# First attention turn: eight of 32 maxima of scores made inside the turn instead of before it

**Profile.** One profiled execution on the slowest core, in us unless ns is written; L12 is line 12 of the kernel. 1 busy time (PEld: TensorE's weight loads), 2 busy tenths in 40 slices (PEclk: granted clock), 3 DMA queues, 4 the chain that ended last, 5 costly groups with the idle time before them and its releaser, 6 DMA issues.

```text
span 603.6 us, 10736 instructions
## 1 busy us (share of the span) xinstructions
PE 564.8 (94%) x3118; PEld 313.4 (52%) x3119; DVE 370.9 (61%) x860; ACT 255.3 (42%) x519; POOL 218.0 (36%) x284
## 2 busy tenths in 40 slices
PE   4889999999999999999999999998999999999881
PEld 3443233233333333333342564668898898897560
DVE  6385676778589785888764569335444444443683
ACT  3113545664865647554668130122343443433000
POOL 6100000000110752008334643441675666767332
PEclk9966998999999999999999999998999999999997
DMA  6243126100311224112101179424555655540691
GB/s 226 42 124 104 34 56 185 36 9 13 82 36 34 92 68 101 26 28 99 44 2 45 70 287 315 131 86 126 147 167 150 181 145 159 169 125 9 267 371 59
DMA packets 42343, 67.18 MB, mean 111 GB/s; under 512 B 9291, under 2 KB 32212, under 8 KB 41948
## 3 DMA queue, kind: packets, MB, share of 16 engines
q1 hardware_dynamic: 30208, 45.62, 25.9%
q0 software_dynamic: 7680, 16.87, 8.1%
q10 hardware_dynamic: 4416, 4.20, 2.1%
HBM read 38.93 MB, written 27.51 MB: 110 GB/s over the span
## 4 chain that ended last, share of the span: by engine, by line
PE 84%; DVE 8%; issue 2%; DMA 2%; ACT 1%; SPq 1%; POOL 1%; DVEq 0%; ACTq 0%; POOLq 0%
PE ps L867 22%; PE ps L1097 11%; PE ps L880 11%; PE ps L1118 7%; PE ps L964 6%; PE ps L816 5%; PE ps L958 3%; PE ps L1083 3%; PE ps L838 3%; PE ps L825 3%; PE ps L893 2%; DVE max_q L1209 2%; PE ps L1108 2%; PE ps L802 2%; PE ps L923 1%
## 5 line engine op out<-in xcount | busy, mean ns | idle before, releaser
L1209 DVE TENSOR_REDUCE max_q<-ps 128x1 f32<-128x512 f32 x256 | 163.8, 686 | 74.1 <-PE ps L838 72.3
L695 ACT ACTIVATE probs<-ps 128x512 f32<-128x512 f32 x256 | 138.0, 596 | 103.0 <-PE ps L867 102.7
L838 PE MATMUL ps<-k_rows,q_rows 31*128 31x512 f32 x512 | 150.2, 682 | 1.7 <-DMA k_rows<-qk_raw 1.7
L867 PE MATMUL ps<-q_rows,k_rows 32*128 32x512 f32 x512 | 146.4, 651 | 0.9 <-DVE max_q L1209 0.9
L545 POOL DMA_INDIRECT results<-y_sb,dest x96 | 94.5, 984 | 65.5 <-issue 35.6
L867 PEld LDWEIGHTS ps<-q_rows,k_rows 32*128 32x128 f32 x512 | 42.0, 186 | 71.5 <-ACT probs L695 51.9
L1097 PE MATMUL ps<-up_sb,oT 128*128 x384 | 72.0, 331 | 0.9 <-issue 0.6
L880 PE MATMUL ps<-probs,v_ext 128*32 128x512 f32 x512 | 69.1, 612 | 1.1 <-ACT probs L695 1.1
L1097 PEld LDWEIGHTS ps<-up_sb,oT 128*128 128x128 f32 x384 | 62.5, 193 | 1.7 <-issue 1.6
L1118 PE MATMUL ps<-down_sb,e_hidT 96*128 x192 | 49.8, 382 | 3.8 <-ACT e_hidT L752 3.8
L498 POOL TENSOR_TENSOR rstd<-veps,mhalf 128x4 f32<-128x4 f32 x4 | 4.1, 1036 | 135.3 <-DVE veps L1291 133.5
(11 more groups left out here) (180 smaller groups left out, 696.6 us busy)
## 6 DMA issues: line engine op xcount, KB each, us to landing
xe<-dispatched SPq DMA_DIRECT2D x96, 129.0 KB, 2.1
up_sb<-results SPq DMA_DIRECT2D x16, 512.0 KB, 8.0
up_sb<-in_up SPq DMA_DIRECT2D x2, 3072.0 KB, 15.6
dispatched<-pad_rows SPq DMA_DIRECT2D x33, 129.0 KB, 4.4
down_sb<-in_down SPq DMA_DIRECT2D x1, 3072.0 KB, 32.1
x<-in_x ACTq DMA_DIRECT2D x4, 512.0 KB, 4.8
q_rows<-qk_raw SPq DMA_DIRECT2D x64, 32.0 KB, 1.9
k_rows<-qk_raw SPq DMA_DIRECT2D x64, 32.0 KB, 1.9
```

What stands on the lines that cost most here:

```text
L695: act.activation(probs[:, u % 8, :], ps[:, st_bank(t.b, g, u), :], ACT.Exp).then_inc(exp_done, 1)
L838: pe.matmul(ps[:, banks[u % len(banks)], :], q_rows[32 * i:32 * i + ONE, b % 2, g, qt * P:(qt + 1) * P], k_rows[32 * i:32 * i + ONE, b % 2 ...
L867: pe.matmul(ps[:, st_bank(b, g, n), :], k_rows[32 * i:32 * i + 32, b % 2, g, kt * P:(kt + 1) * P], q_rows[32 * i:32 * i + 32, b % 2, g, :] ...
L1209: dve.tensor_reduce(max_q[:, g % 2, qt, i:i + 1], ps[:, banks[(16 * g + n) % len(banks)], :], AXX, ALU.max).then_inc(max_done, 1)
```

**Timings so far.**

| what | value |
| --- | --- |
| median of 3 runs | 603.33 us (603.01 to 604.4) |
| the profiled execution | 605.35 us, span 603.6 us |
| TensorE busy | 564.8 us (94%) |
| VectorE busy | 370.9 us (61%) |
| ScalarE busy | 255.3 us (42%) |
| chain that ended last | TensorE 84%, VectorE 8% |
| loads of rows of queries, issue to landing | median 1.9 us, longest 3.0 us |
| granted TensorE clock, 37.2 to 49 us | 0.50 |
| granted TensorE clock, 49 to 57 us | 0.58 |
| granted TensorE clock, 57 to 81 us | 1.00 |

**Computes.**

```python
h = _layernorm(x) * (1 + ca) + sa
xq, xk = (h @ wq.T), (h @ wk.T)                      # reshaped to heads
scores = jnp.einsum('bqhd,bkhd->bhqk', xq, xk)
probs = jax.nn.softmax(scores, axis=-1)
out = jnp.einsum('bhqk,bkhd->bqhd', probs, xv).reshape(bsz, seqlen, dim)
x = x + ga * (out @ wo.T)
...
h = _layernorm(x) * (1 + cb) + sb
x = x + gb * mixture_of_experts(h)
```

**Patch.** Before the first turn 24 scores and maxima are made instead of 32, the last eight of them in three banks instead of five. The turn begins that much behind, makes two scores at each place as before, and six instead of two at places 12 and 22, four more each, which make up the eight. MAX0, MAX1 and MAX2 of the first turn move from places 0, 8 and 16 to 6, 12 and 19. MAX steps with odd numbers now stand ahead of the projections of their place in every turn.

```diff
--- before.py
+++ after.py
@@ -57,8 +57,8 @@
 
     LEAD = ("TP0", "TP1", "QK0", "QK1", "QK2", "QK3", "V0", "V1", "MAX3")
 
-    FIRST = {"MAX0": 0, "TP0": 1, "TP1": 3, "QK0": 5, "QK1": 7, "MAX1": 8, "MOD0": 9, "MOD1": 11, "V0": (13, 15),
-             "MAX2": 16, "MODT": 17, "QK2": (19, 21), "QK3": (23, 25), "MAX3": 26, "V1": (27, 29), "NT0": 30, "NT1": 31}
+    FIRST = {"TP0": 1, "TP1": 3, "QK0": 5, "MAX0": 6, "QK1": 7, "MOD0": 9, "MOD1": 11, "MAX1": 12, "V0": (13, 15),
+             "MODT": 17, "MAX2": 19, "QK2": (19, 21), "QK3": (23, 25), "MAX3": 26, "V1": (27, 29), "NT0": 30, "NT1": 31}
 
     MIDDLE = {"MAX0": 0, "QK0": 1, "WO0": 3, "WO1": 5, "QK1": (7, 9), "MAX1": 10, "V0": (11, 13), "HT0": 14, "HT1": 15,
               "MAX2": 16, "LOG": 17, "QK2": (19, 21), "QK3": 23, "MAX3": 24, "RANK": 25, "V1": (27, 29), "NT0": 30, "NT1": 31}
@@ -292,6 +292,8 @@
         PAIRS = MT // 2
         WO_G_AT = (18, 20, 22, 26)
         ONE = P // G - 1
+        AHEAD = 24
+        CATCH = (12, 22)
 
         def apart(eng):
 
@@ -323,6 +325,18 @@
         def h2_columns(s, k):
 
             return h2T[:, s, k, :] if s < B - 1 else h2T_late[:, k, :]
+
+        def scores_at(t, place):
+
+
+            if t.mod:
+                made = [AHEAD + 2 * p + 4 * sum(p > at for at in CATCH) for p in (place, place + 1)]
+                ahead = range(*made)
+            elif place < 16 or t.pre:
+                ahead = range(32 + 2 * place, 34 + 2 * place)
+            else:
+                ahead = ()
+            return [(t.b + u // 64, u // 16 % NG, u % 16) for u in ahead]
 
         def st_bank(b, g, n):
 
@@ -656,7 +670,7 @@
 
             def between(t, place):
 
-                for g in (0, 2):
+                for g in range(NG):
                     if t.at(f"MAX{g}", place):
                         negate_max(t, g)
                 for k in range(KD):
@@ -671,9 +685,6 @@
                 for c in range(4):
                     if t.at(f"QK{c}", place):
                         raw_qk(t, c)
-                for g in (1, 3):
-                    if t.at(f"MAX{g}", place):
-                        negate_max(t, g)
                 if t.next and place in (18, 20, 22, 26):
                     normalise(turn_of[t.b + 1], [(18, 20, 22, 26).index(place)])
                 if t.post:
@@ -972,7 +983,7 @@
                         values(t.b, g, place // 2 % 4 - 1)
                     elif g or t.post:
                         values(t.b if g else t.b - 1, (g - 1) % NG, TJ - 1)
-                for m in (0, 2):
+                for m in range(NG):
                     if t.at(f"MAX{m}", place):
                         turn_max(t, m)
                 for k in range(KD):
@@ -992,9 +1003,6 @@
                 for c in range(4):
                     if t.halves(f"QK{c}", place):
                         project_qk(t, c, t.halves(f"QK{c}", place))
-                for m in (1, 3):
-                    if t.at(f"MAX{m}", place):
-                        turn_max(t, m)
                 if t.at("MODT", place):
                     modulation_columns(t)
                 if t.at("LOG", place):
@@ -1013,12 +1021,8 @@
                     for u in range(0, 16, step):
                         for n in range(u, u + step):
                             scoreT(t.b, g, n)
-                        if step == 2:
-                            for n in (u, u + 1):
-                                if g < 2:
-                                    score(t.b, g + 2, n)
-                                else:
-                                    score(t.b + 1, g - 2, n)
+                        for bgn in scores_at(t, 8 * g + u // 2):
+                            score(*bgn)
                         for n in range(u, u + step, 2):
                             between(t, 8 * g + n // 2)
 
@@ -1052,10 +1056,10 @@
                 if n in (3, 7):
                     project_v(lead, n // 4)
             turn_max(lead, 3)
-            for n in range(16):
-                score(0, 1, n, SC + ST[0:2])
-
-            pe.wait_ge(max_done, 32)
+            for n in range(AHEAD - 16):
+                score(0, 1, n)
+
+            pe.wait_ge(max_done, 16)
             pe.wait_ge(ones_ld, 16)
             turn(turns[0])
             pe.wait_ge(sh_ld, 48)
@@ -1508,14 +1512,10 @@
                         weights_end(t)
 
             def turn(t):
-                for g in range(NG):
-                    for u in range(16):
-                        if g < 2:
-                            score_max(t.b, g + 2, u)
-                        elif t.pre:
-                            score_max(t.b + 1, g - 2, u)
-                        if u % 2:
-                            between(t, 8 * g + u // 2)
+                for place in range(32):
+                    for bgn in scores_at(t, place):
+                        score_max(*bgn)
+                    between(t, place)
 
             def finish(t):
 
@@ -1559,8 +1559,8 @@
             for n in range(16):
                 score_max(0, 0, n, SC + ST[0:2])
             minus_mean_over_deviation(TJ, NT, 2)
-            for n in range(16):
-                score_max(0, 1, n, SC + ST[0:2])
+            for n in range(AHEAD - 16):
+                score_max(0, 1, n)
             for t in turns:
                 turn(t)
             finish(fin)
```

**Effect.** The edit cost 1.6% of the run time.

The changed kernel takes 613.6 us (611.28 to 614.74), the kernel before 603.43 us (602.82 to 604.41) beside it: 1.0158 times, with a 95% interval of 1.0138 to 1.0178. It is slower by about 10 us.

What follows compares the result with a forecast made beforehand. It took VectorE to set the pace before the turn and TensorE to have no idle time inside it; -2.9 + 2.7 + 3.0 + 1.1 = +3.9 us, taken as 3.7, gave 607.0 us, range 604.0 to 609.4.

Steps and rivals of the forecast that it cites:

- The start moves by 2.9 us: Before the first turn: the first transposed score starts at about 46.2 instead of 49.06, bounded by the row of maxima; minus 2.9 us.
- All of it is kept: From the turn's start on: the sum counts the earlier start in full, minus 2.9 us, with no part lost later.
- The row of maxima turned at place 6 makes TensorE wait 1.1 us at place 8: Place 8: the row, needed at 69.46, lands at about 70.7 after evacuation, four issues and landing; plus 1.1 us.
- Six scores at place 22 cost 2.7 us: Place 22: three scores go at once, three each wait for a maximum, values follow half a microsecond after the sixth; plus 2.7.
- Six scores at place 12 cost 3.0 us: Place 12: VectorE is late, with modulation before its maxima; less a wait that exists already, plus 3.0 us.
- up to 2 us more: First turn: the stalls may let the granted clock fall to half for a few microseconds; up to 2 us, outside the sum.
- Nothing else moves: Rest of the kernel: the sum of +3.9 us has no term beyond the start, places 12 and 22 and the row of maxima.

**Why the direction was right and the size wrong.**

The prediction was 607.0 us, 604.0 to 609.4, and the kernel took 613.6. The direction was right, for the stated reason: more is put into the first turn than is taken out before it. The main cause of the loss is that the two batches of extra scores cost TensorE 6.35 and 3.16 us inside the turn, while the eight scores fewer before it bring the start forward by 3.07 us, of which 1.51 are left a few places later. With the first batch moved from place 12 to place 14, each batch of four extra scores cost 3.16 us (0.79 a score). With the eight made one at a time they cost 7.4 us together, the clean ones 0.84 each. Before the turn a score costs 0.60 us of VectorE's pace (16 maxima in 9.66 us), but taking eight out saved 0.38 us a score, as the row of maxima then ends last. Of the first batch's 6.35 us, 3.19 come from its place, most of them from a fall of TensorE's clock there.

Step by step, against the 8.74 us by which the changed kernel is behind from place 23 on:

- **The start moves by 2.9 us.** It moved by 3.07, from 49.06 to 45.99, and by the wait that was named, the row of maxima behind the weight loads. Right.
- **All of it is kept.** Wrong, and not noticed. TensorE ran at a granted clock of 0.50 (1.2 GHz) until 55.7 us before and until 55.9 us after. The work that starts earlier runs at half clock for longer: at place 5 only 1.51 us of the 3.07 are left. Four of the kernels do the same work up to place 8, and in their profiles the clock rose at 54.7, 55.5, 55.9 and 56.7 us; at place 5 they had lost 0.84, 0.94, 1.56 and 1.59 us of their earlier start (which itself was 2.14 to 3.07 us). With 28 scores ahead the clock rose at about 51 us in the profiled run, and 1.73 us of earlier start grew to 2.76. The Trainium skill (TensorE: Matmul & The Clock Gate, Part 1: The HAM clock gate) says that the point at which the clock rises differs from run to run of one kernel, as the monitor runs on its own and doesn't start with the kernel; the four rises from 54.7 to 56.7 us agree.
- **The row of maxima turned at place 6 makes TensorE wait 1.1 us at place 8.** It waited 0.60 us. The mechanism was right, the size nearly double.
- **Six scores at place 22 cost 2.7 us.** They cost 3.16, close, and for the stated reason. The last three scores wait for maxima: the sixth starts 1.94 us after the first maximum does (114.28 against 112.34), as the prediction had it. The values then start 1.05 us later (115.33) and not half a microsecond; that is the missing half. What the batch would cost with enough banks wasn't run. Making the scores one at a time, with a bank free for each, didn't help, since a third score at a place still kept the values back by 0.84 us. A likely reason, not tested by itself: an ordinary score stands in the same group as another one and two transposed scores, in other strips of rows, and these four together take 1.07 us; an extra one has no such partners. The Trainium skill (TensorEngine Tiling (Array Packing), Key Properties) says that tiles of the array can load weights and multiply in parallel; the 1.07 us for four agree.
- **Six scores at place 12 cost 3.0 us.** The largest error: they cost 6.35. That VectorE comes late, with the second modulation, was foreseen; the half clock behind it was left as a remark of "up to 2 us more", outside the sum. TensorE stood idle 0.97 us before 82.59, then the granted clock fell, to 0.52 on average between 83 and 90 us. Moved to place 14, the same batch cost 3.16 us and the clock stayed at 1.00; the whole kernel then took 610.27 us. The other 3.19 us belong to place 12. Their split is an estimate from the two traces. VectorE's lateness gives 0.95 us: the first maximum begins 2.20 us after the place does at place 12 (79.65 to 81.85) and 1.25 at place 14 (85.44 to 86.69). From the first maximum to the projection that ends the next place it is 8.14 us against 5.05, that is 3.09 more, some 0.3 of it the row of maxima turned there and the rest at half clock. Against this stand 0.86 us that places 12 and 13 waited in the kernel before too, and which fall away. So the lateness was priced about right, and the half clock, which the sum left out, is the larger part. Why the clock fell there isn't shown; at place 14 there was neither the lateness nor the fall.
- **Nothing else moves.** Two terms were missed, and in the two profiled executions they cancel. The broadcast of the modulation is sent behind the row of maxima of place 12; VectorE waited 2.68 us for it ahead of the maxima of places 19 and 20, and TensorE lost 1.06 us. Against it, the kernel before has a stretch at half clock of its own at 96.6 us, and the changed kernel, at full clock there, won 1.02 us between places 15 and 19, in spite of a wait of 1.08 us for ScalarE at place 19. That gain is probably luck of this one execution of the kernel before (its clock is told below), while the loss comes with the change: with only the MAX steps moved it was 1.18 us.

In sum: -3.07 + 1.56 (gain of the start lost at half clock) + 0.67 (places 5 to 11) + 6.35 + 0.03 - 1.02 + 1.06 + 3.16 = 8.74 us. The prediction's sum had -2.9 + 1.1 + 3.0 + 2.7. So the steps that failed are the start kept in full (1.56 us) and place 12 (3.35 us more than its 3.0, most of it half clock), and, smaller, the broadcast (1.06), which wasn't in it. Half clock accounts for 1.56 us and, by the estimate, for about 2.8 at place 12. The moved MAX steps, run alone in the kernel before, took 0.44% (0.26 to 0.62%).

The profiled executions differ by 7.2 us and the medians by 10.2. The profiled execution of the kernel before took 605.35 us, 1.9 above its median, and that of the changed kernel 612.54, 1.1 below its own, which is the whole gap. The first has a part that the traces show: it was at half clock from 96.6 to 100 us, and for 3.4 us after 410, where the changed kernel got 1.5 us back; its mean clock was 0.970. Of 24 other executions of the kernel before, the 17 with a mean clock of 0.974 or more took 601.0 to 603.6 us, and the 7 with 0.970 to 0.973 took 604.3 to 606.1. At a mean clock of 0.976 it took 602.2 to 603.6 us and the changed kernel, in three executions, 611.28 to 612.06. So most of the loss is there at an equal clock too, about 8.7 us.

What stays open is why the clock fell at place 12, and what the batch there would cost without that. With the modulation one place earlier the half clock was 3.4 us instead of 6.7, but VectorE was as late as before and the moved modulation lost about 1.6 us itself (612.4 us), so the two causes weren't taken apart.

**What to carry to other kernels.**

Before work is moved out of a stretch that one engine sets into a stretch that another sets, take its price in both: here a score costs 0.60 us by VectorE outside, of which 0.38 could be saved, and 0.79 us inside, so the move loses at either of the places where the batch was cheap. A price per piece taken from pieces that run beside others needn't hold for a piece that is added alone: 0.84 us here, against 1.07 for four together. Put a batch where the engine that drains it is up to date: the same six scores cost 3.2 us at one place and 6.4 us two places earlier.

**What the runs showed of the hardware.**

An earlier start didn't bring the rise of the clock forward. The turn began 3.07 us earlier, and the granted clock rose at 55.9 us against 55.7. Among four kernels that are alike up to place 8 it rose between 54.7 and 56.7 us; with 28 scores ahead it rose near 51. In the changed kernel a group of modulation matmuls (1.88 us), a place's scores and 0.97 us of idle time were followed by half clock from about 83.3 to 90 us, and TensorE is shown busy for 7.00 of 7 us there: the busy time doesn't show the fall, the granted clock does.

A single extra score with a bank free, at full clock, kept the next matmuls back by 0.84 us, where an ordinary group of two scores and two transposed ones takes 1.07 us in all.
